# A decoder layer on one core: the first keys and half queries of cross-attention made in self-attention's tail, and the first loads of the split context put in front

## The chip, the core and the metric

The kernel runs on one core of a Trainium2 chip. A core has TensorE (PE in the profile, its weight loads PEld), VectorE (DVE), ScalarE (ACT), GpSimd (POOL) and SyncE (SP), which here only issues transfers. Each engine takes its instructions in order; the engines wait for one another on semaphores. The metric is the device time of one execution in microseconds; lower is better.

## The reference

One decoder layer with norms behind each part, for x of 8 x 112 x 512 and a context of 8 x 375 x 256, all in f32:

```python
x = layernorm(x + self_attention(x))             # 16 heads of 32, band mask, softmax
x = layernorm(x + cross_attention(x, ctx))       # 16 heads of 128
x = layernorm(x + ffn(x))                        # 8 experts, top 2, and a shared one

# cross-attention
q = rmsnorm((x @ Wq).reshape(B, Sq, H, D), gq)
k = rmsnorm((ctx @ Wk).reshape(B, Skv, H, D), gk)
v = (ctx @ Wv).reshape(B, Skv, H, D)
out = softmax(q k^T / sqrt(D)) v                 # per batch and head
return out.reshape(B, Sq, H * D) @ Wo
```

## The kernel before

Matrices are split into a high part in fp32r and a remainder (`_hi`, `_lo`), and each matrix product is three products (`three_products`, lines 84 to 88): high by high, and both mixed ones. Someone has to make each pair: ACT mostly copies the high part, DVE or POOL subtracts to get the remainder.

**Self-attention** (`self_attention`) is one block of instructions. It runs in slots: one slot is one group of four heads (a quad) of one batch, 32 in all (N), and a loop over `SLOTS = N + 9` slots holds the stages of up to ten of them at a time. Slot s makes the scores of u = s, the shift by the row maximum of s on POOL (line 393), the exponentials of s - 1 on ACT (446), the scaling of the probabilities of s - 2 on POOL (374), their turn on TensorE (639), the outputs of s - 3 (631), and the output product of s - 4 into `sa_y_ps`. Four of those end a tile of 128 tokens, which DVE adds to `resid` (525), and after that come the norm (548 to 554, with the powers on POOL, 366 and 368), a turn on TensorE (129), and the copies `xT_hi` (ACT, 134) and `xT_lo` (DVE, 138), from which cross-attention makes its queries. Beside that, slots in `ctx_slots` split the context of one batch each (ACT 474, DVE 565), the last two of them behind slot 31, and at `s == N + 2` POOL makes the remainders of cross-attention's first weights, `wk_lo` and `wq_lo`, and the product of the gains (383 and 388). From slot 32 on no new scores start; that is the tail. At the end of the block all engines meet.

**Cross-attention** (`cross_and_experts`) is the next block. Here a slot is one batch of one pair of heads, 64 in all (`N = PAIRS * B`), and `run_slots` writes the first 12, then a loop over the pairs, then the rest. A slot makes the keys of its batch (`xa_k_ps`), their sums of squares on DVE (1308), the power on POOL (1007 and 1010), `k_hat` (1330 and 1334), and in the next slots the turned keys `kT_hi` (ACT, 1113) and `kT_lo`, scores, exponentials, the turned probabilities, and two slots after its keys the product with the context rows (`context_of`, 1655 to 1660). Queries are made in half queries of 448 tokens by one head (`queries`, `queries_out`), twice two for each pair; `sum_squares` (1640) and `query_scale` (968) give their norm. Slot 0 has, behind its keys, the first two half queries and their sums of squares:

```python
if s == 0:
    queries(0, 0)
    queries(0, 1)
    sum_squares(0, 0)
```

The context rows `xa_nat` (two buffers) of batch u are split in slot u + 1 of the first eight, and stored in `ctx_split`, from where the seven other pairs load them again. `load_nat(b, i, u)` loads those that slot u + 2 multiplies; it waits until the context product of u - 2 is done (`c_ready`). All of it is issued by SP, in one written order. Around the first loads it is:

```python
clear(0)                                   # behind a wait for POOL's zeros in y_sb
sp.wait_ge(sem["nat_0_stored"], 16 * HALF)
sp.wait_ge(sem["nat_1_stored"], 16 * HALF)
load_nat(0, 0, B)
load_nat(1, 0, B + 1)
```

`clear` (854) writes zeros over a part of `sorted_x`, which the experts need much later. POOL makes the zeros in slot 10 (1026). Behind these stands the loop over the pairs, which begins with the loads of pair 2's `wq` and `wk`. Experts follow cross-attention in the same block.

## Time and profile before

| | |
|---|---|
| time, median of 3 runs | 1152.65 us (1150.49 to 1154.57) |
| the profiled execution | 1150.77 us, span 1149.0 us, mean granted TensorE clock 0.961 |
| busy share of the span | TensorE 92%, DVE 61%, ACT 46%, POOL 44% |
| self-attention | to 172.5 us |
| cross-attention | 172.5 us to some 870 us, then the experts |

Times in the profile are counted from the start of the span. The busy share of an engine is an average over stages; which engine or wait sets the pace is read from a stage's own rows. TensorE's clock has two levels, 1.2 and 2.4 GHz; a granted clock of 1.00 is the higher one, and a stretch at 0.75 had half its time at each.

### The profile page before, as it was taken

How to read it: one execution, taken by the hardware profiler on the slowest of the kernel's cores; microseconds unless marked ns; L12 is line 12 of the kernel's file. 1: busy time of each engine (PE TensorE's matmuls, PEld its weight loads, DVE VectorE, ACT ScalarE, POOL GpSimd, SP SyncE). 2: the span in 40 equal slices, each digit the busy share in tenths (PEclk: the TensorE clock that was granted, in tenths of full speed). 3: DMA queues.
4: the chain of work that ended last, by engine and by line, in shares of the span. 5: the costliest groups of instructions: out<-in, count | busy, mean ns of one | idle time of the engine just before them, and what ended most of it. 6: DMA issues, size and time to landing. Idle time of an engine off the chain costs nothing.

```text
span 1149.0 us, 20147 instructions
## 1 busy us (share of the span) xinstructions
PE 1061.6 (92%) x7134; PEld 941.6 (82%) x7134; DVE 703.0 (61%) x1218; ACT 528.1 (46%) x1034; POOL 510.4 (44%) x466
## 2 busy tenths in 40 slices
PE   7979858999499999999999999999988979999997
PEld 6856537899499999999999999999977857777785
DVE  4367872666266666666666666766785444555546
ACT  5344533554145445544545545454542325555510
POOL 0256652844153353353543534533464334444443
PEclk9988988999689999999999999999999999999999
DMA  8001003331322322323322332333320549999932
GB/s 318 11 29 54 2 1 86 136 120 66 126 92 108 102 89 109 105 101 110 105 88 108 115 111 76 111 125 106 133 77 5 192 170 344 382 382 392 341 114 100
DMA packets 44696, 153.45 MB, mean 134 GB/s; under 512 B 3704, under 2 KB 3704, under 8 KB 41568
## 3 DMA queue, kind: packets, MB, share of 16 engines
q1 hardware_dynamic: 42400, 145.38, 35.2%
q0 software_dynamic: 2240, 7.34, 1.9%
q8 instruction: 34, 0.56, 0.2%
q14 instruction: 22, 0.18, 0.0%
HBM read 130.04 MB, written 22.66 MB: 133 GB/s over the span
## 4 chain that ended last, share of the span: by engine, by line
PE 63%; issue 6%; POOL 6%; DVE 4%; ACT 2%; another core or an unknown queue 1%; DMA 1%; POOLq 0%; DVEq 0%; SPq 0%; ACTq 0%
PE ex_raw_ey_ps L1871 5%; PE xa_y_ps L86 5%; PE xa_y_ps L87 4%; PE xa_y_ps L88 4%; PE ex_raw_gu_ps L86 4%; PE xa_k_ps L86 4%; PE ex_raw_gu_ps L88 3%; PE ex_raw_gu_ps L87 3%; PE xa_k_ps L88 3%; PE xa_k_ps L87 3%; PE xa_c_ps L1660 3%; PE xa_turn_ps L1691 3%; PE xa_c_ps L1655 3%; PE xa_c_ps L1656 3%; PE xa_y_ps L1640 3%
## 5 line engine op out<-in xcount | busy, mean ns | idle before, releaser
L1007 POOL TENSOR_TENSOR xa_k_ms<-xa_k_ss,xa_sum_eps 125x6 f32<-125x6 f32 x64 | 12.9, 201 | 279.4 <-DVE xa_k_ss L1308 279.4
L1293 DVE TENSOR_TENSOR xa_kT_lo<-xa_turn_ps,xa_kT_hi 128x750 fp32r<-128x750 f32 x63 | 59.2, 940 | 124.7 <-ACT xa_kT_hi L1113 124.7
L1022 POOL TENSOR_TENSOR xa_probs<-xa_probs,xa_inv_sum 112x750 f32<-112x750 f32 x63 | 97.9, 1554 | 63.5 <-DVE xa_inv_sum L1342 63.5
L86 PE MATMUL xa_k_ps<-land_xa_wk_hi,land_xa_ctx 128*125 128x256 f32 x384 | 114.6, 299 | 2.8 <-PEq L205 1.7
L88 PE MATMUL xa_k_ps<-land_xa_wk_lo,land_xa_ctx 128*125 128x256 f32 x384 | 111.6, 291 | 0.0
L87 PE MATMUL xa_k_ps<-land_xa_wk_hi,land_xa_ctx 128*125 128x256 f32 x384 | 111.5, 290 | 0.0
L1655 PE MATMUL xa_c_ps<-xa_probsT_hi,xa_nat 125*128 125x224 f32 x384 | 94.0, 278 | 18.6 <-DMA xa_nat<-ctx_split 15.9
L1656 PE MATMUL xa_c_ps<-xa_probsT_hi,xa_nat 125*128 125x224 f32 x384 | 93.7, 278 | 0.0
L1655 PEld LDWEIGHTS xa_c_ps<-xa_probsT_hi,xa_nat 125*128 125x128 f32 x384 | 74.9, 195 | 19.8 <-DMA xa_nat<-ctx_split 16.1
L1010 POOL TENSOR_TENSOR xa_k_inv<-xa_k_ms,neg_half 125x6 f32<-125x6 f32 x64 | 84.9, 1326 | 8.4 <-POOL xa_k_ms L1007 6.7
L1109 ACT ACTIVATE xa_k_sq<-xa_k_ps 125x512 f32<-125x512 f32 x64 | 38.3, 598 | 106.4 <-PE xa_k_ps L88 106.4
L1135 ACT ACTIVATE xa_probs<-xa_scores_ps,xa_bias,xa_q_scale 112x375 f32<-112x375 f32 x126 | 82.7, 662 | 8.5 <-DVE xa_bias L1318 5.6
L1129 ACT CAST xa_probsT_hi<-xa_turn_ps 125x672 fp32r<-125x672 f32 x62 | 44.7, 721 | 80.0 <-PE xa_turn_ps L1733 80.0
L86 PEld LDWEIGHTS xa_k_ps<-land_xa_wk_hi,land_xa_ctx 128*125 128x125 f32 x384 | 75.3, 196 | 6.1 <-issue 3.1
L87 PEld LDWEIGHTS xa_k_ps<-land_xa_wk_hi,land_xa_ctx 128*125 128x125 f32 x384 | 75.6, 197 | 2.6
L88 PEld LDWEIGHTS xa_k_ps<-land_xa_wk_lo,land_xa_ctx 128*125 128x125 f32 x384 | 75.3, 196 | 0.0
L1656 PEld LDWEIGHTS xa_c_ps<-xa_probsT_hi,xa_nat 125*128 125x128 f32 x384 | 74.8, 195 | 0.5
L1288 DVE TENSOR_TENSOR xa_cT_lo<-xa_c_ps,xa_cT_hi 128x448 fp32r<-128x448 f32 x61 | 37.9, 621 | 52.9 <-ACT xa_cT_hi L1104 52.9
L1308 DVE TENSOR_REDUCE xa_k_ss<-xa_k_sq 125x6 f32<-125x768 f32 x64 | 60.8, 951 | 14.1 <-ACT xa_k_sq L1117 14.1
L1660 PE MATMUL xa_c_ps<-xa_probsT_lo,xa_nat 125*128 125x224 f32 x384 | 65.3, 279 | 1.3 <-DVE xa_probsT_lo L1324 1.3
L393 POOL TENSOR_TENSOR sa_masked<-sa_masked,sa_row_max 112x448 f32<-112x448 f32 x32 | 30.9, 966 | 77.9 <-DVE sa_row_max L519 77.9
L1104 ACT CAST xa_cT_hi<-xa_c_ps 128x448 fp32r<-128x448 f32 x61 | 32.5, 534 | 68.5 <-PE xa_c_ps L1660 68.5
(324 smaller groups left out, 3304.0 us busy)
## 6 DMA issues: line engine op xcount, KB each, us to landing
xa_nat<-ctx_split SPq DMA_DIRECT2D x56, 750.0 KB
ex_raw_raw<-in_w_units SPq DMA_DIRECT2D x15, 1408.0 KB, 7.4
ex_raw_raw<-in_w_units SPq DMA_DIRECT2D x15, 768.0 KB
land_ex_raw<-in_w_units SPq DMA_DIRECT2D x8, 1408.0 KB, 8.0
land_ex_raw<-in_w_units SPq DMA_DIRECT2D x8, 768.0 KB, 7.4
ctx_split<-xa_nat SPq DMA_DIRECT2D x8, 750.0 KB
sorted_x<-ex_raw_y_sb SPq DMA_DIRECT2D x7, 768.0 KB, 10.6
ex_raw_x_nat<-sorted_x SPq DMA_DIRECT2D x21, 256.0 KB, 8.1
```

Of the source, the lines that this page charges most:

```text
L86: pe.matmul(out, st_hi, mv_hi, start=first, stop=False)
L87: pe.matmul(out, st_lo, mv_hi, start=False, stop=False)
L88: return pe.matmul(out, st_hi, mv_lo, start=False, stop=last)
L1010: pool.tensor_tensor(k_inv[0:KT, :], k_ms[0:KT, :], env["neg_half"][0:KT, 0:2 * KT_N], ALU.pow).then_inc(sem["kinv_done"], 1)
L1022: pool.tensor_tensor(probs[0:T, u % 2], probs[0:T, u % 2], inv_sum[0:T, u % 2, :].unsqueeze(2).broadcast_to([T, 2, KV]), ALU.mult).then_in ...
L1135: act.activation(probs[0:T, u % 2, h, :], scores_ps[0:T, h, 0:KV], ACT.Exp, bias=bias[0:T, u % 2, h:h + 1], scale=q_scale[0:T, u % B // HA ...
L1293: dve.tensor_tensor(kT_lo[:, :, 0:KV], turn_ps[:, :, 0:KV], kT_hi[:, :, 0:KV].bitcast(F32), ALU.subtract).then_inc(sem["kT_lo_done"], 1)
L1308: dve.tensor_reduce(k_ss[0:KT, :], k_sq[0:KT, :].rearrange("p (a d) -> p a d", d=XA_DH), AX_X, ALU.add).then_inc(sem["kss_done"], 1)
L1655: pe.matmul(c_view[:, c], nat[0:KT, u % 2, 0, at], probsT_hi[0:KT, :, cols], start=(t == 0), stop=False)
L1656: pe.matmul(c_view[:, c], nat[0:KT, u % 2, 1, at], probsT_hi[0:KT, :, cols], start=False, stop=False)
L1660: mm = pe.matmul(c_view[:, c], nat[0:KT, u % 2, 0, at], probsT_lo[0:KT, :, cols], start=False, stop=(t == KT_N - 1))
L1871: mm = pe.matmul(ey_ps[:, n % 2, :], hT[:, c * P:(c + 1) * P], raw[u % RING][:, w], start=(c == 0), stop=(c == HC - 1))
```

## The change

Cross-attention's keys of batch 0 and the first two half queries are made at the end of self-attention, in PSUM banks that the scores and the turned probabilities have left; slot 0 of cross-attention is gone, and `run_slots` begins with slot 1. The stages behind self-attention's slot 31 are no longer in the loop but written out one by one, on each engine in its own order. POOL's remainders of `wk` and `wq` and the product of the gains go from the tail into slots 18, 22 and 25. The contexts 4 and 5 are split one slot earlier; 6 and 7 stay in the tail, and their remainders are POOL's instead of DVE's. SP loads the first raw context rows (`nat_raw`) in self-attention, behind the last exponentials. In cross-attention SP's first load from `ctx_split` stands behind the last store and ahead of the clear, and the second is ahead of the clear too. Buffers and semaphores that both blocks use are taken out of cross-attention (`front_views`), on the place of self-attention's `qT`, `kT`, `mask`, `masked` and `V`. No sum and no product is left out or added.

```diff
 def run_slots(eng, slot, head, lag, groups):
-    for s in range(head):
+    for s in range(1, head):
         slot(s, 0)
...
-        ctx_slots = {8: 0, 10: 1, 12: 2, 14: 3, 29: 4, 31: 5, 33: 6, 35: 7}
+        ctx_slots = {8: 0, 10: 1, 12: 2, 14: 3, 28: 4, 30: 5}
...
@@ SP, self-attention
+            sp.wait_ge(sem["exp_done"], N)
+            sp.dma_start(env["nat_raw"][0:KT, 0], ctx_nat[0, :, 0, :]).then_inc(first["nat_raw_0_loaded"], 16)
...
@@ POOL, self-attention: a slot, and behind the loop
-            for s in range(SLOTS):
+            for s in range(N):
                 u = s - 2
...
-                if s == N + 2:
-                    for w in ("wk", "wq"):
...
+                if s == 18:
+                    weights_low("wk")
+                if s == 22:
+                    weights_low("wq")
+                if s == 25:
                     pool.wait_ge(first["gains_loaded"], 16)
...
+            scaled(N - 2)
+            scaled(N - 1)
+            power(TILES - 2)
+            pool.wait_ge(first["kss_done"], 1)
+            pool.tensor_tensor(env["k_ms"][0:KT, :], env["k_ss"][0:KT, :], env["sum_eps"][0:KT, :],
+                               ALU.add).then_inc(first["kms_done"], 1)
+            pool.wait_ge(first["kms_done"], 1)
+            pool.tensor_tensor(env["k_inv"][0:KT, :], env["k_ms"][0:KT, :], half[0:KT, 0:2 * KT_N],
+                               ALU.pow).then_inc(first["kinv_done"], 1)
+            power(TILES - 1)
+            wait(pool, "ln_done", TILES)
+            for k in (6, 7):
...
+                pool.tensor_tensor(ctx[:, k, CC:2 * CC, :], part, ctx[:, k, 0:CC, :].bitcast(F32),
+                                   ALU.subtract).then_inc(sem["ctx_lo_done"], 1)
@@ ACT, behind the loop
+            exponentials(N - 1)
+            outputs_high(N - 3)
+            copy_probsT(N - 2)
+            outputs_high(N - 2)
+            context_high(6)
+            act.wait_ge(first["k_ready"], 2)
+            act.activation(k_sq[0:KT, :].rearrange("p (a n) -> p a n", a=KT_N), k_view, ACT.Square).then_inc(first["k_sq_done"], 2)
+            copy_probsT(N - 1)
+            outputs_high(N - 1)
+            context_high(7)
+            act.wait_ge(first["gain_ready"], 1)
+            queries_out(0)
+            turn_high(act, TILES - 2)
+            queries_out(1)
+            turn_high(act, TILES - 1)
@@ DVE, behind the loop
+            add_output(TILES - 2)
+            sums(N - 1)
+            outputs_low(N - 3)
+            turn_low(dve, TILES - 3)
+            outputs_low(N - 2)
+            means(TILES - 2)
+            dve.wait_ge(first["k_sq_done"], 2)
+            dve.tensor_reduce(env["k_ss"][0:KT, :], k_sq[0:KT, :].rearrange("p (a d) -> p a d", d=XA_DH), AX_X,
+                              ALU.add).then_inc(first["kss_done"], 1)
+            normalise(TILES - 2)
+            outputs_low(N - 1)
+            add_output(TILES - 1)
+            means(TILES - 1)
+            dve.wait_ge(first["kinv_done"], 1)
+            dve.tensor_tensor(k_hat[0:KT, :].rearrange("p (a h d) -> p a h d", a=KT_N, h=2),
...
+            normalise(TILES - 1)
+            dve.wait_ge(first["gain_ready"], 1)
+            queries_low(0)
+            turn_low(dve, TILES - 2)
+            queries_low(1)
+            turn_low(dve, TILES - 1)
@@ TensorE, behind the loop
+            outputs(N - 3)
+            first_keys((0,))
+            turn_probs(N - 2)
+            output_product(N - 4)
+            outputs(N - 2)
+            first_keys((1, 2))
+            turn_probs(N - 1)
+            output_product(N - 3)
+            outputs(N - 1)
+            output_product(N - 2)
+            output_product(N - 1)
+            first_queries(0)
+            turn(pe, TILES - 2)
+            first_queries(1)
+            turn(pe, TILES - 1)
@@ SP, cross-attention
-            load_raw(0)
             load_raw(1)
...
+            sp.wait_ge(sem["nat_0_stored"], 16 * HALF)
+            load_nat(0, 0, B)
             sp.dma_start(gate_w, gateT).then_inc(xs["gate_loaded"], 16)
             sp.dma_start(gate_b, gate_bias.partition_broadcast(P)).then_inc(xs["gate_loaded"], 16)
+            sp.wait_ge(sem["nat_1_stored"], 16 * HALF)
+            load_nat(1, 0, B + 1)
             sp.wait_ge(xs["consts_set"], 1)
             clear(0)
-            sp.wait_ge(sem["nat_0_stored"], 16 * HALF)
-            sp.wait_ge(sem["nat_1_stored"], 16 * HALF)
-            load_nat(0, 0, B)
-            load_nat(1, 0, B + 1)
@@ TensorE, cross-attention
-                if s == 0:
-                    queries(0, 0)
-                    queries(0, 1)
-                    sum_squares(0, 0)
...
+            sum_squares(0, 0)
             run_slots(pe, slot, HEAD, 0, PAIRS)
```

`first_keys(tiles)` makes six products for each tile of 125 keys into a bank of `sa_scores_ps`, `first_queries(h)` makes the 12 of half query h, and `queries_out(h)` and `queries_low(h)` read it out as in cross-attention's own.

## Rows read from the trace of the kernel before

**Rows 1.** The page: engines; groups (busy, mean ns, idle before, its releaser).

```profile
PE 1061.6 (92%) x7134; PEld 941.6 (82%) x7134; DVE 703.0 (61%) x1218; ACT 528.1 (46%) x1034; POOL 510.4 (44%) x466
...
L1655 PE MATMUL xa_c_ps<-xa_probsT_hi,xa_nat 125*128 125x224 f32 x384 | 94.0, 278 | 18.6 <-DMA xa_nat<-ctx_split 15.9
...
L1308 DVE TENSOR_REDUCE xa_k_ss<-xa_k_sq 125x6 f32<-125x768 f32 x64 | 60.8, 951 | 14.1 <-ACT xa_k_sq L1117 14.1
```

**Rows 2.** Stretches: length, busy PE, PEld, DVE, ACT, POOL, clock, DMA share, GB/s.

```profile
150.00:173.00 23.00, 11.73 (x84) 7.23 (x83) 16.65 (x30) 7.58 (x16) 12.64 (x15) 0.75 0.00 0
...
400.00:800.00 400.00, 397.06 (x2935) 379.93 (x2934) 269.71 (x448) 199.55 (x410) 175.09 (x151) 0.99 0.30 103
```

**Rows 3.** Timeline of self-attention's tail: start, duration, engine, line, operation.

```profile
160.61 1.28 POOL L383 TENSOR_TENSOR land_xa_wk_lo<-land_xa_wk_raw,land_xa_wk_hi 128x512 fp32r<-128x512 f32 x1
...
161.85 2.56 POOL L383 TENSOR_TENSOR land_xa_wq_lo<-land_xa_wq_raw,land_xa_wq_hi 128x1024 fp32r<-128x1024 f32 x1
162.10 3.10 DVE L565 TENSOR_TENSOR land_xa_ctx<-sa_xT_raw,land_xa_ctx 128x750 fp32r<-128x750 f32 x1
...
163.21 0.40 PE L88 MATMUL sa_y_ps<-sa_qk_lo,sa_oT_hi 128*128 128x512 f32 x1
...
166.33 0.92 DVE L565 TENSOR_TENSOR land_xa_ctx<-sa_xT_raw,land_xa_ctx 128x750 fp32r<-128x750 f32 x1
```

**Rows 4.** Timeline of cross-attention's slot 0 and the first product of slot 1.

```profile
172.53 0.55 PE L86 MATMUL xa_k_ps<-land_xa_wk_hi,land_xa_ctx 128*125 128x256 f32 x1 [1.73 <-PEq L205]
...
180.11 0.63 ACT L1092 ACTIVATE xa_qT_hi<-xa_y_ps,gain 128x448 fp32r<-128x448 f32 x1 [2.98 <-PE xa_y_ps L88]
...
181.28 0.68 DVE L1273 SCALAR_TENSOR_TENSOR xa_qT_lo<-xa_y_ps,gain,xa_qT_hi 128x448 fp32r<-128x448 f32 x1 [0.34 <-ACT xa_q_sq L1096]
...
186.74 1.70 PE L1640 MATMUL xa_y_ps<-ones,xa_q_sq 128*112 128x1 f32 x16 [1.97 <-DVE xa_qT_lo L1273]
...
188.30 0.36 PE L86 MATMUL xa_k_ps<-land_xa_wk_hi,land_xa_ctx 128*125 128x256 f32 x1
```

**Rows 5.** Chain that ended last: start, time a query or key product adds.

```profile
177.82 0.37 PE xa_y_ps L86
...
179.00 0.20 PE xa_y_ps L87
...
249.77 0.12 PE xa_k_ps L87
```

**Rows 6.** Timeline of self-attention's slot 19: POOL's scaling and TensorE's turn.

```profile
111.43 1.15 POOL L374 TENSOR_TENSOR sa_probs<-sa_probs,sa_inv_sum 112x448 f32<-112x448 f32 x1
...
112.67 0.59 PE L639 MATMUL sa_probsT_ps<-ident,sa_probs 112*112 112x112 f32 x4
```

**Rows 7.** Timeline around the first loads from `ctx_split` (SPq: SP's queue).

```profile
259.74 10.68 SPq L840 DMA_DIRECT2D ctx_split<-xa_nat  x2
...
269.27 0.50 PE L1660 MATMUL xa_c_ps<-xa_probsT_lo,xa_nat 125*128 125x224 f32 x3
...
291.84 0.53 POOL L1026 MEMSET ex_raw_y_sb<- 128x512 f32 x1
...
292.92 2.10 SPq L845 DMA_DIRECT2D xa_nat<-ctx_split  x2
...
305.01 0.56 PE L1655 MATMUL xa_c_ps<-xa_probsT_hi,xa_nat 125*128 125x224 f32 x1 [15.92 <-DMA xa_nat<-ctx_split]
```

**Rows 8.** Timeline of ACT: its key copy in slots 10, 11, 18 and 19.

```profile
284.00 0.79 ACT L1113 CAST xa_kT_hi<-xa_turn_ps 128x750 fp32r<-128x750 f32 x1
...
312.44 0.79 ACT L1113 CAST xa_kT_hi<-xa_turn_ps 128x750 fp32r<-128x750 f32 x1
...
388.35 0.79 ACT L1113 CAST xa_kT_hi<-xa_turn_ps 128x750 fp32r<-128x750 f32 x1
...
397.54 0.79 ACT L1113 CAST xa_kT_hi<-xa_turn_ps 128x750 fp32r<-128x750 f32 x1
```

**Rows 9.** Stretch in which one load from `ctx_split` runs alone (columns as rows 2).

```profile
309.20:318.00 8.80, 8.80 (x52) 8.40 (x52) 5.15 (x8) 4.03 (x8) 1.53 (x2) 0.86 0.32 124
```

More of the change, by code:

```diff
@@ L468, in _ @@
                 if s in ctx_slots:
[L469 to L474 removed]
+                    context_high(ctx_slots[s])
                 if s in (17, 21):
@@ new lines, in context_low, with queries_low @@
+            def context_low(k):
+                part, _ = ctx_part(k)
+                wait(dve, "ctx_hi_done", k + 1)
+                dve.tensor_tensor(ctx[:, k, CC:2 * CC, :], part, ctx[:, k, 0:CC, :].bitcast(F32),
+                                  ALU.subtract).then_inc(sem["ctx_lo_done"], 1)
+            def queries_low(h):
+                dve.wait_ge(first["q_sq_done"], h + 1)
+                dve.scalar_tensor_tensor(out=qT_lo[:, h, 0:HT], in0=q_view[h], scalar=env["gain"][:, 0:1],
+                                         in1=qT_hi[:, h, 0:HT].bitcast(F32), op0=ALU.mult,
+                                         op1=ALU.subtract).then_inc(first["q_lo_done"], 1)
@@ new lines, in _ @@
+            for s in range(N):
+                u = s
+                wait(dve, "scores_ready", u + 1)
+                wait(dve, "exp_done", u - 1)
+                dve.tensor_tensor(masked[0:T, u % 2], scores_ps[0:T, :, 0:T], mask[0:T],
+                                  ALU.add).then_inc(sem["masked_done"], 1)
+                wait(dve, "masked_done", u + 1)
+                wait(dve, "shifted_done", u - 1)
+                dve.tensor_reduce(row_max[0:T, u % 2, :], masked[0:T, u % 2], AX_X, ALU.max).then_inc(sem["max_ready"], 1)
@@ new lines, in _, with scores @@
+            wait(pe, "consts_set", 8)
+            def scores(u):
+                b, q = divmod(u, QUADS)
+                wait(pe, "proj_copied", max(4, proj_done(q, b // HALF)))
+                wait(pe, "masked_done", u)
+                cols = slice(b * T, (b + 1) * T)
+                for r in range(QUAD):
+                    rows = slice(r * SA_DH, (r + 1) * SA_DH)
+                    mm = pe.matmul(scores_ps[0:T, r, 0:T], qT[rows, q, cols], kT[rows, q, cols], start=True, stop=True)
+                mm.then_inc(sem["scores_ready"], 1)
@@ new lines, in outputs @@
+            def outputs(u):
+                b, q = divmod(u, QUADS)
+                wait(pe, "probsT_copied", u + 1)
+                wait(pe, "v_copied", b + 1)
+                wait(pe, "oT_lo_done", u)
+                for r in range(QUAD):
+                    head = q * P + r * SA_DH
+                    mm = pe.matmul(o_ps[r * SA_DH:(r + 1) * SA_DH, 0:T], V[0:T, b % 3, head:head + SA_DH],
+                                   probsT[0:T, u % 2, r * T:(r + 1) * T], start=True, stop=True)
+                mm.then_inc(sem["o_ready"], 1)
@@ new lines, in first_keys @@
+            def first_keys(tiles):
+                pe.wait_ge(first["wk_lo_done"], 1)
+                wait(pe, "ctx_lo_done", 1)
+                wait(pe, "masked_done", N)
+                for t in tiles:
+                    cols = slice(t * KT, (t + 1) * KT)
+                    for c in range(CC):
+                        mm = three_products(pe, k_view[:, t, :], ctx[:, 0, c, cols], ctx[:, 0, CC + c, cols],
+                                            env["wk_hi"][:, c, :], env["wk_lo"][:, c, :], c == 0, c == CC - 1)
+                mm.then_inc(first["k_ready"], 1)
@@ new lines, in first_queries @@
+            def first_queries(h):
+                pe.wait_ge(first["wq_lo_done"], 1)
+                wait(pe, "turn_lo", HALF)
+                wait(pe, "masked_done", N)
+                if h == 1:
+                    wait(pe, "probsT_copied", N)
+                w = slice(h * XA_DH, (h + 1) * XA_DH)
+                for c in range(DC):
+                    mm = three_products(pe, q_view[h], env["wq_hi"][:, c, w], env["wq_lo"][:, c, w],
+                                        xT_hi[:, c, 0:HT], xT_lo[:, c, 0:HT], c == 0, c == DC - 1)
+                mm.then_inc(first["q_ready"], 1)
@@ L641, in _ @@
+            for s in range(N):
+                scores(s)
+                if s >= 3:
+                    outputs(s - 3)
+                if s >= 2:
+                    turn_probs(s - 2)
                 t = ends_tile(s - 8)
```

286 lines of the change are left out of this document (137 added, 149 removed).

## The prediction

> **What bounds the kernel now.** I read the page first, then stretches of the span, the timeline where TensorE is not busy, and last the stretches by DMA. The page has TensorE busy for 1061.6 of 1149.0 us [rows 1]. Between 400 and 800 us it is busy 397.06 of 400 at a granted clock of 0.99 [rows 2], so nothing that only frees another engine is worth anything there. Time can come only from stretches where TensorE stands still, and the change touches two of them. The first is self-attention's tail and cross-attention's opening. From 150 to 173 us TensorE is busy 11.73 of 23.00 us at a clock of 0.75 [rows 2]; self-attention's last output product ends at 163.61 [rows 3] and cross-attention's first keys start at 172.53 [rows 4], 8.92 us apart, and nearly all of it goes to the last tile's norm and turn. Slot 0 of cross-attention then makes the keys of batch 0, half queries 0 and 1 and their sums of squares in series, and slot 1 starts only at 188.30 [rows 4]. The second is one wait of 15.92 us for `ctx_split` that ends at 305.01 [rows 7]; the page has 15.9 us of such waits in all [rows 1]. It is no slow transfer: the two loads are issued at 292.92, right behind the clear, which SP may issue only after POOL's memset of 291.84; the last store had been issued some 22 us earlier [rows 7].
>
> **1. POOL's subtractions move into the loop.** `wk_lo` (1.28 us) and `wq_lo` (2.56) [rows 3] go behind POOL's shift in slots 18 and 22, and the product with the gains into slot 25. Behind the shift in POOL's queue stands the scaling of probabilities. In slot 19 it ends at 111.43 + 1.15 = 112.58 and TensorE's turn starts at 112.67 [rows 6]: there is no slack. The same holds four slots later (124.98 + 1.15 = 126.13 against 126.18), so the pattern occurs twice. TensorE works in order, so scores and the next mask move too, and the slots that follow are filled with products of values. Nothing gives the time back. Slot 19 costs about 1.3. In slot 22 DVE's normalisation stands beside `wq_lo`. A DVE subtraction that takes 0.92 took 3.10 and ended only when POOL's `wq_lo` and the gain behind it were done [rows 3]; I let DVE wait likewise, which makes slot 23 2.6 late, not 2.2. I take +3.9, with ends 0 (the tail's slack takes it all) and 5.2 (the sum, 3.84, and 1.4 of lower clock after the longer stops). The gain's product has the time of a later wait; I cost it at nothing, and it would be under 1 us.
>
> The Trainium skill's page "SBUF — State Buffer", section "Who interferes with whom", says that a DVE instruction with two SBUF inputs, or in a mode with two ports, and a GpSimd instruction that reads SBUF exclude one another for the whole instruction. By it the remainders read from PSUM would not be touched, only the normalisation; the term would be 3.9 by the rule and 3.3 if the two only shared. The 3.10 us row bears it out.
>
> **2. The tail by hand.** On TensorE come 18 products of keys (0.12 each, 2.2 us in all) [rows 5], before the last output product. On DVE comes a sum of 0.95 [rows 1] ahead of the last remainder, on ACT squares over the same columns, which I count alike, ahead of the copy of the last probabilities. That is 4.1 us. Off the path go what stood in the same places: ACT's and DVE's split of the contexts 6 and 7, and the collision of 3.10 - 0.92 = 2.2 us [rows 3]. DVE's two remainders go to POOL, behind its last power, where each takes some 1.9 us (1.28 for 512 columns [rows 3], here 750); both fit under the queries, and if they didn't, the block would end that much later. I let the last output product be 0.6 late. Behind it, TensorE makes 12 products of 0.20 [rows 5], turns tile 5 (four products of 128 columns, 0.6 by the same row), and makes 12 more: 5.4 us. Under those runs tile 6's norm, which the old tail waited for. Then come the read-out of the second half query, 180.11 to 181.96, 1.85 [rows 4], and tile 6's remainder, 0.7 like the query's: together 8.0, and with 0.3 to the next block 8.3 against 8.92 before. So -0.6 + 0.6 = 0 at full clock. At half clock a query product is 0.37 [rows 5]: 24 x 0.17 = 4.1 more, and the keys 1.7. The tail's clock was 0.75 [rows 2], but the gaps in which it fell are now filled; I take a quarter of the 4.1: +1.0, with ends -1.5 (the 0.6, and the hidden part of the collision) and +5.8.
>
> **3. Cross-attention opens with slot 1.** Of 172.53 to 188.30, 15.77 us, what is left is the 16 small sums, 1.70 [rows 4], and some 0.2 to start. That is -13.9. The ends are -14.1 and -12.8 (the sums at half clock). The first raw context is loaded in self-attention now; the second is still issued where the block starts and is used in slot 2, so it has slot 0's 15.8 us less, and slot 1 and the sums, some 9 us, remain. A load of twice its size takes 8.8 [rows 9], so I see no wait.
>
> **4. The load stands ahead of the clear.** Between ACT's key copies of slots 10 and 11 lie 312.44 - 284.00 = 28.44 us; the same two places one pair later lie 397.54 - 388.35 = 9.19 apart [rows 8]. What goes is 19.25: the wait, and 3.3 in which TensorE ran slowly behind it. Is the load early enough? SP issues its last two stores from 259.74 to 270.42 [rows 7]; the load also wants context 6, done at 269.77 [rows 7]. So it goes out at about 270.5 instead of 292.92. One load takes 8.8 us at a DMA share of 0.32 [rows 9]. Alone it lands at 279.3; behind the last store, which moves as much, at 270.5 + 17.6 = 288.1; TensorE comes to it at 305.01 - 15.92 = 289.09 [rows 7]. No wait either way, though the margin can be 1 us. The second load wants context 7 and is wanted by context 9, one slot later in both, so it has about the same time and nothing in front of it but the first. The clear and pair 2's weights still stand behind POOL's memset, at the same place in the slots as before, and ahead of two row loads fewer. I take -19.2, with ends -20.2 and -12 (7 us of wait stay).
>
> **Sum.** 3.9 + 1.0 - 13.9 - 19.2 = -28.2. The profiled execution took 1150.77 us, 1.77 around its span and 1.88 under the median of 1152.65, so 1122.6 on its own footing; I say 1123.
>
> **The rivals.** *Transfers run one after another and later.* The share of 0.32 says that one row load leaves two thirds of the DMA engines idle [rows 9], but it doesn't say that the next one may have them. If they queue, and a load takes the 12.1 us that the first one took from 292.92 to 305.01 [rows 7], the first lands at 279.3 + 12.1 = 291.4, 2.3 late, and the load for slot 12, behind the clear and two weights, about as much; with the clock that falls behind a wait, +5: 1128. Chance 0.15. The Trainium skill's page "DMA: Bandwidth & Descriptors", section "Why a DMA increments its semaphore by 16 and not by 1", says that a transfer runs on as many engines, at most 16, as divide its outermost sizes: 125 rows would go on 5 of 16, the lowest, and so all of them on the same 5. The share of 0.32 agrees (5/16 is 0.31). By the rule the load does queue behind the store, and only its length decides.
>
> *The tail is long.* TensorE runs at half clock through keys and queries, and the loop loses 5.2: +4.8 + 1.3 + 1: 1130. For it speaks 0.75 [rows 2], against it the closer order. 0.17.
>
> *The loop loses nothing.* POOL's added work is taken up by waits in the slots behind: -4 to -5, 1118. Against it the zero slack [rows 6]. 0.13.
>
> *Slower.* A mechanism that ends there must cost 28 us: the granted clock. The stops that are removed are also rests. If the mean clock fell from the 0.961 of this run (the table above) so far that 1061.6 us of TensorE work grew by more than 28.2, below 0.961 x 1061.6 / 1089.8 = 0.936, the kernel would end slower than 1150.8; at 0.93 it would take 1158. Against it: 400 us at 397.06 busy and 0.99 [rows 2]. 0.03. *It does nothing*: slot 1 waits for another input and the wait for the load moves to slot 11 or 12 whole: 1150. 0.02.
>
> **How the numbers follow.** My forecast has 0.50 with 1119 to 1127 of its own. Rivals above it reach 1128 to 1130, the two together 1133; the one below reaches 1118, with the better end of the tail 1115. So the range is 1115 to 1133. Faster by over 0.3% (3.5 us, about what this measurement can tell from no change): 0.95; within 0.02; slower 0.03.
>
> **What would show it.** Right, if slot 1's keys start near 179; no TensorE wait for `ctx_split` longer than 2 us is left, with slots 10 and 11 some 9 us apart; the last scores of self-attention start near 154.3, not 150.43; TensorE is busy through most of the stretch between the last product and the block's end. Wrong, if the load is issued at 270 and still waited for, if POOL's queue holds up the tail's last power, or if cross-attention's first slots grow by what was taken from slot 0.

## The result and the profile after

The changed kernel takes 1119.17 us (median of 10 runs, 1115.08 to 1125.36) beside 1155.76 us (10 runs) for the kernel before on the same chip: a ratio of 0.9689, 95% interval 0.9652 to 0.9726. Two more series of the same two kernels gave 0.9729 (0.9690 to 0.9768) and 0.9742 (0.9710 to 0.9775). The forecast was 1123.

The profiled execution of the changed kernel took longer than any of these ten: 1128.92 us, span 1127.2, mean granted clock 0.965. Two further profiled executions of the same program, from the later series, have spans of 1120.2 (clock 0.975) and 1121.8 (0.968). They stand beside it wherever a stretch differs from one execution to the next.

First the page of the changed kernel: TensorE's busy time, and the group that answers to the one with the load's wait in [rows 1].

```profile
PE 1064.8 (94%) x7134; PEld 943.0 (84%) x7134; DVE 701.8 (62%) x1215; ACT 527.2 (47%) x1033; POOL 512.0 (45%) x468
...
L1821 PE MATMUL xa_c_ps<-xa_probsT_hi,xa_nat 125*128 125x224 f32 x384 | 93.0, 276 | 2.7 <-ACT xa_probsT_hi L1301 2.7
```

TensorE does the same work in a span 22 us shorter, and the 15.9 us behind a DMA are gone. Next, stretches of the changed kernel (length, busy PE, PEld, DVE, ACT, POOL, clock, DMA share, GB/s): the last scores of self-attention to the block's end; that end to slot 1's first keys; key copy 10 to 11; the steady part.

```profile
163.70:182.80 19.10, 16.14 (x122) 12.42 (x121) 13.23 (x26) 9.37 (x20) 10.72 (x12) 0.99 0.06 21
...
182.80:185.30 2.50, 2.00 (x16) 2.03 (x17) 0.03 (x1) 0.00 (x0) 0.14 (x2) 0.81 0.23 50
...
279.86:289.06 9.20, 9.20 (x73) 8.94 (x72) 6.60 (x11) 4.84 (x10) 4.26 (x5) 1.00 0.24 92
...
400.00:800.00 400.00, 397.43 (x2961) 380.61 (x2960) 271.72 (x451) 200.90 (x413) 171.99 (x151) 1.00 0.31 107
```

And one stretch of the kernel before, the same two key copies [rows 8]:

```profile
284.00:312.44 28.44, 12.52 (x73) 12.07 (x73) 6.60 (x11) 4.85 (x11) 4.42 (x5) 0.64 0.35 112
```

The same 73 products took 12.52 us of work at a clock of 0.64 in 28.44 us, and take 9.20 us at 1.00 now. So the wait cost its 15.92 us and 3.3 more in which TensorE ran slowly. In the tail TensorE was busy 11.73 of 23.00 us at 0.75 [rows 2]; now it is busy 16.14 of 19.10 at 0.99.

Every profile can be cut at the same nine points: the start and the end, DVE's masks of slots 0, 18 and 31 of self-attention, and ACT's key copies 1, 10, 11 and 64 of cross-attention. In the table each column is the time between two of them in us; "clock" is TensorE's granted clock between masks 18 and 31. The experiments' names are explained below.

| kernel | to mask 0 | masks 0-18 | masks 18-31 | clock | mask 31 to copy 1 | copies 1-10 | 10-11 | 11-64 | to the end | span |
|---|---|---|---|---|---|---|---|---|---|---|
| before | 24.5 | 84.7 | 43.1 | 0.96 | 39.9 | 91.9 | 28.4 | 543.0 | 293.6 | 1149.0 |
| changed | 25.9 | 87.0 | 51.4 | 0.80 | 25.2 | 90.4 | 9.2 | 538.1 | 300.0 | 1127.2 |
| changed, again (e1) | 26.2 | 86.4 | 47.3 | 0.96 | 24.5 | 88.7 | 9.2 | 542.4 | 295.6 | 1120.2 |
| changed, third (e9) | 24.6 | 84.6 | 49.5 | 0.86 | 25.3 | 90.3 | 9.2 | 541.4 | 296.9 | 1121.8 |
| loads only (e2) | 26.3 | 84.8 | 43.0 | 0.96 | 40.3 | 88.7 | 9.2 | 541.3 | 296.2 | 1129.7 |
| old load order (e3) | 26.7 | 86.0 | 48.8 | 0.93 | 24.4 | 88.8 | 28.5 | 541.4 | 293.0 | 1137.5 |
| POOL in loop only (e4) | 26.1 | 84.9 | 49.7 | 0.86 | 38.3 | 90.3 | 28.4 | 540.8 | 292.5 | 1151.0 |
| ahead of shift (e5) | 26.1 | 86.4 | 42.8 | 0.96 | 23.8 | 90.3 | 9.2 | 542.4 | 295.5 | 1116.5 |
| ahead of shift, again (e10) | 26.7 | 87.0 | 44.8 | 0.89 | 25.3 | 90.3 | 9.2 | 541.4 | 294.6 | 1119.3 |
| queries in opening (e6) | 26.1 | 86.5 | 47.3 | 0.96 | 36.3 | 90.3 | 9.2 | 541.3 | 297.1 | 1134.1 |
| halves behind shift (e7) | 25.7 | 86.5 | 45.9 | 0.96 | 25.9 | 88.7 | 9.2 | 542.5 | 294.0 | 1118.5 |
| subtractions twice (e8) | 24.6 | 84.8 | 53.1 | 0.84 | 25.4 | 90.3 | 9.2 | 543.8 | 294.4 | 1125.6 |

Three columns move with the change, and by terms of their own: masks 18 to 31 lose, the way to the first key copy and the step from copy 10 to 11 gain. The others differ between executions of one program too, by 2 us or, copies 11 to 64 and the stretch to the end, by 4 (538.1 and 542.4, 300.0 and 295.6).

**Where the loop loses.** The timeline of the changed kernel at slots 18, 19, 22 and 23: DVE's normalise of a tile, POOL's subtractions, POOL's scaling of slot 23, and the two turns of TensorE that wait for a scaling.

```profile
115.02 1.70 DVE L618 TENSOR_SCALAR resid<-resid,ln_mv,ln_rstd 128x512 f32<-128x512 f32 x1
115.16 1.28 POOL L398 TENSOR_TENSOR land_xa_wk_lo<-land_xa_wk_raw,land_xa_wk_hi 128x512 fp32r<-128x512 f32 x1
117.57 0.60 PE L767 MATMUL sa_probsT_ps<-ident,sa_probs 112*112 112x112 f32 x4 [1.10 <-POOL sa_probs L391]
...
132.15 2.66 DVE L618 TENSOR_SCALAR resid<-resid,ln_mv,ln_rstd 128x512 f32<-128x512 f32 x1
132.16 2.36 POOL L398 TENSOR_TENSOR land_xa_wq_lo<-land_xa_wq_raw,land_xa_wq_hi 128x1024 fp32r<-128x1024 f32 x1
134.48 1.11 POOL L391 TENSOR_TENSOR sa_probs<-sa_probs,sa_inv_sum 112x448 f32<-112x448 f32 x1
135.65 0.59 PE L767 MATMUL sa_probsT_ps<-ident,sa_probs 112*112 112x112 f32 x4 [2.15 <-POOL sa_probs L391]
...
137.87 0.73 PE L747 MATMUL sa_scores_ps<-sa_kT,sa_qT 32*112 32x112 f32 x8
```

The scaling stands behind the subtraction in POOL's queue, and TensorE waits 1.10 and 2.15 us for it where [rows 6] have no wait. The normalise starts beside each subtraction and ends only behind it: 1.70 and 2.66 us, where the tile of slot 26 takes 0.52. The last row is what follows the second stop: the scores take 0.73 us, the clock having fallen; ahead of that stop (132.71) they took 0.46.

**What the tail looks like now**, from the last scores to slot 1's keys:

```profile
163.70 0.54 PE L747 MATMUL sa_scores_ps<-sa_kT,sa_qT 32*112 32x112 f32 x8
...
174.72 0.39 PE L88 MATMUL sa_y_ps<-sa_qk_lo,sa_oT_hi 128*128 128x512 f32 x1
...
178.41 3.12 POOL L437 TENSOR_TENSOR land_xa_ctx<-sa_xT_raw,land_xa_ctx 128x750 fp32r<-128x750 f32 x2 [0.66 <-DVE resid L618]
...
182.15 0.68 DVE L138 TENSOR_TENSOR xT_lo<-sa_proj_ps,xT_hi 128x512 fp32r<-128x512 f32 x1
183.30 2.15 PE L1806 MATMUL xa_y_ps<-ones,front_q_sq 128*112 128x1 f32 x16 [2.44 <-PEq L216]
...
185.31 0.56 PE L86 MATMUL xa_k_ps<-land_xa_wk_hi,land_xa_ctx 128*125 128x256 f32 x1
```

From the last scores to the block's end (182.15 + 0.68 = 182.83) it is 19.1 us, with 18 key and 24 query products more than before, when it was 21.8 (150.43 to 172.20). Counted from mask 31 it is 18.5 in each of the three profiles and was 20.0. From the block's end to slot 1's keys it is 2.5 us, where 172.20 to 188.30 [rows 4] was 16.1.

**The load.** SP's queue, POOL's memset and the first product that needs the load:

```profile
255.58 10.69 SPq L1016 DMA_DIRECT2D ctx_split<-xa_nat  x2
266.39 0.76 SPq L1021 DMA_DIRECT2D xa_nat<-ctx_split  x1
...
277.84 0.76 SPq L1021 DMA_DIRECT2D xa_nat<-ctx_split  x1
...
284.78 0.28 PE L1821 MATMUL xa_c_ps<-xa_probsT_hi,xa_nat 125*128 125x224 f32 x1
...
287.70 0.53 POOL L1199 MEMSET ex_raw_y_sb<- 128x512 f32 x1
```

The first load goes out behind the last store and 21 us ahead of the memset that held it before [rows 7]. It has 18.4 us until TensorE comes to it, and TensorE waits for nothing there. It needs most of that time: by the trace's records of its semaphore it landed at 281.35, 15.0 us behind its issue and 3.4 us ahead of TensorE. The last store (landed at 275.08), this load and the second (287.28) move 750 KB each and land some 6 us apart, and all the while the DMA share (last but one) stays at that of one transfer:

```profile
266.40:284.80 18.40, 18.40 (x137) 17.68 (x137) 11.27 (x19) 8.37 (x16) 6.41 (x7) 1.00 0.32 116
```

### The profile page after: what moved, and what is told of

Its sections match the earlier page's. It is cut to its first block, busy times and chain, and to the rows that moved or that the text cites. A ratio compares the mean times of both kernels' runs of the same rounds, so it can differ in the third digit from the quotient of the medians.

```text
span 1127.2 us, 20151 instructions
## 1 busy us (share of the span) xinstructions
PE 1064.8 (94%) x7134; PEld 943.0 (84%) x7134; DVE 701.8 (62%) x1215; ACT 527.2 (47%) x1033; POOL 512.0 (45%) x468
## 4 chain that ended last, share of the span: by engine, by line
PE 63%; issue 6%; POOL 6%; DVE 5%; ACT 2%; another core or an unknown queue 2%; POOLq 0%; DVEq 0%; ACTq 0%
PE ex_raw_ey_ps L2034 5%; PE xa_y_ps L86 5%; PE xa_y_ps L88 4%; PE xa_y_ps L87 4%; PE ex_raw_gu_ps L86 3%; PE xa_k_ps L86 3%; PE ex_raw_gu_ps L88 3%; PE ex_raw_gu_ps L87 3%; PE xa_k_ps L88 3%; PE xa_k_ps L87 3%; PE xa_c_ps L1826 3%; PE xa_c_ps L1821 3%; PE xa_c_ps L1822 3%; PE xa_turn_ps L1857 3%; PE xa_turn_ps L1899 3%
## 5 line engine op out<-in xcount | busy, mean ns | idle before, releaser
L1180 POOL TENSOR_TENSOR k_ms<-k_ss,sum_eps 125x6 f32<-125x6 f32 x63 | 12.6, 200 | 249.6 <-DVE k_ss L1477 249.6
L86 PE MATMUL xa_k_ps<-land_xa_wk_hi,land_xa_ctx 128*125 128x256 f32 x378 | 110.6, 293 | 0.9 <-DVE front_k_hat L1503 0.6
L87 PE MATMUL xa_k_ps<-land_xa_wk_hi,land_xa_ctx 128*125 128x256 f32 x378 | 107.8, 285 | 0.0
L88 PE MATMUL xa_k_ps<-land_xa_wk_lo,land_xa_ctx 128*125 128x256 f32 x378 | 107.8, 285 | 0.0
L1183 POOL TENSOR_TENSOR k_inv<-k_ms,neg_half 125x6 f32<-125x6 f32 x63 | 83.4, 1324 | 8.3 <-POOL k_ms L1180 6.6
L1281 ACT ACTIVATE front_k_sq<-xa_k_ps 125x512 f32<-125x512 f32 x63 | 37.7, 598 | 98.9 <-PE xa_k_ps L88 98.9
L86 PEld LDWEIGHTS xa_k_ps<-land_xa_wk_hi,land_xa_ctx 128*125 128x125 f32 x378 | 72.1, 191 | 3.5 <-issue 0.9
L87 PEld LDWEIGHTS xa_k_ps<-land_xa_wk_hi,land_xa_ctx 128*125 128x125 f32 x378 | 72.1, 191 | 2.5
L88 PEld LDWEIGHTS xa_k_ps<-land_xa_wk_lo,land_xa_ctx 128*125 128x125 f32 x378 | 72.0, 190 | 0.0
L410 POOL TENSOR_TENSOR sa_masked<-sa_masked,sa_row_max 112x448 f32<-112x448 f32 x32 | 30.8, 964 | 86.4 <-DVE sa_row_max L643 86.4
L1477 DVE TENSOR_REDUCE k_ss<-front_k_sq 125x6 f32<-125x768 f32 x63 | 59.9, 951 | 8.3 <-ACT front_k_sq L1289 8.3
L1483 DVE TENSOR_REDUCE xa_row_max<-xa_scores_ps 112x2 f32<-112x750 f32 x63 | 58.5, 929 | 0.0
```

The costliest lines, as they stand in the source:

```text
L86: pe.matmul(out, st_hi, mv_hi, start=first, stop=False)
L87: pe.matmul(out, st_lo, mv_hi, start=False, stop=False)
L88: return pe.matmul(out, st_hi, mv_lo, start=False, stop=last)
L1183: pool.tensor_tensor(k_inv[0:KT, :], k_ms[0:KT, :], env["neg_half"][0:KT, 0:2 * KT_N], ALU.pow).then_inc(sem["kinv_done"], 1)
L1477: dve.tensor_reduce(k_ss[0:KT, :], k_sq[0:KT, :].rearrange("p (a d) -> p a d", d=XA_DH), AX_X, ALU.add).then_inc(sem["kss_done"], 1)
L1483: dve.tensor_reduce(row_max[0:T, u % 2, :], scores_ps[0:T, :, 0:KV], AX_X, ALU.max).then_inc(sem["max_done"], 1)
```

## The experiments

Kernels e1, e2, e4 and e5 were timed on one chip beside the kernel before (median 1152.15 us), e3, e6, e7 and e8 on a second (1153.24), e9 and e10 on a third (1147.39).

**Changed again (e1) and third (e9).** The changed kernel, nothing edited.

> The changed kernel once more, unaltered, as the yardstick for the other runs. In the profile of the changed kernel the last scores of self-attention start at 163.70 us against 150.43 before, 13.3 us late, and the experts take 6.4 us longer at a granted clock of 0.96 instead of 0.99. Theory A (the sum): loads -19.2, opening -13.6, tail -2.6, loop +4; so about 31 us below the kernel before, and what that one profile lost beyond +4 in the loop and 6.4 in the experts was low clock of one execution: a second profile has the last scores within 5 us of 150.43 and the experts near 302 us. Rival B: the loop's 13 us belong to the kernel: the last scores start near 163 again.

> The changed kernel itself once more, beside the next one on the same chip, so that the two can be compared directly: a ratio to before of 0.969 to 0.973 as in its two earlier series.

1121.74 us, ratio 0.9729 (0.9690 to 0.9768), and 1118.20 us, 0.9742 (0.9710 to 0.9775), a little above the expected 0.973. The table shows what repeats: 25 us to the first copy and 9.2 us from copy 10 to 11, each time. The loop does not: 47.3, 49.5 and 51.4 us. The last scores of e1 start at 158.10, 7.7 us later than before, so neither mark was met (within 5, near 163); the stretch to the end is back at 295.6, as theory A has it.

**Loads only (e2).** The kernel before, with SP's new order alone:

```diff
+sp.wait_ge(sem["nat_0_stored"], 16 * HALF)
+load_nat(0, 0, B)
 sp.dma_start(gate_w, gateT).then_inc(xs["gate_loaded"], 16)
...
+sp.wait_ge(sem["nat_1_stored"], 16 * HALF)
+load_nat(1, 0, B + 1)
 sp.wait_ge(xs["consts_set"], 1)
 clear(0)
-sp.wait_ge(sem["nat_0_stored"], 16 * HALF)
-sp.wait_ge(sem["nat_1_stored"], 16 * HALF)
-load_nat(0, 0, B)
-load_nat(1, 0, B + 1)
```

> The kernel before with nothing but the first two loads from ctx_split moved ahead of the gate's loads and the clear. Theory A: 19.2 us less (1131.5 on the profile's footing, ratio 0.983), no wait for xa_nat longer than 1 us, slots 10 and 11 9.2 us apart. Rival: the stop also let the clock or the weights of pair 2 catch up, and 5 to 8 us come back in slots 11 to 13: 11 to 14 us less, ratio 0.988 to 0.990.

1134.00 us, ratio 0.9842 (0.9816 to 0.9869): 18 us less than the kernel before beside it, near theory A's 19.2 and not the rival's 11 to 14. Its stretch around copies 10 and 11 (columns as above) has no gap on TensorE:

```profile
270.00:300.00 30.00, 30.00 (x220) 28.86 (x221) 20.42 (x35) 15.32 (x31) 11.95 (x13) 1.00 0.41 142
```

**Old load order (e3).** The changed kernel with the same lines turned back.

> The changed kernel with SyncE's loads of context back in the order of before (the clear of GpSimd first, then both first loads). Theory A (the term of the prediction): the 15.9 us wait in front of cross-attention's slot 10 comes back and nothing else moves, so it stands 18 to 20 us behind the changed kernel, near 1139, a ratio to before of 0.986 to 0.990; its distance from slot 10 to slot 11 is 28 us again instead of 9. Theory B: with the opening 14 us shorter the slots come earlier, but the loads hang on GpSimd's clear, which stands where it stood; the wait grows to some 30 us, the gain of the opening is lost and it stands at 0.999 to 1.003. Theory C: the order alone was worth less inside the changed kernel than alone, since the first loads now meet other transfers: 10 to 15 us behind the changed kernel, 0.981 to 0.985.

1139.28 us, ratio 0.9886 (0.9840 to 0.9932), 17 to 21 us behind the three medians of the changed kernel. The step from copy 10 to 11 is 28.5 us again. SP issues both loads at 283.61, and TensorE stands:

```profile
283.61 2.10 SPq L1021 DMA_DIRECT2D xa_nat<-ctx_split  x2
...
296.34 0.55 PE L1821 MATMUL xa_c_ps<-xa_probsT_hi,xa_nat 125*128 125x224 f32 x1 [16.57 <-DMA xa_nat<-ctx_split]
```

Theory A holds; theory C's 10 to 15 us are too few. The wait did not grow with the shorter opening (16.57 us against 15.92 [rows 7]): POOL's memset stands in the stream of the slots and came earlier with them, so theory B, which had it fixed, falls. With e2 the order of the loads is shown to be worth 18 us alone and 17 to 21 inside the whole, and 19.2 and 19.3 us between copies 10 and 11.

**POOL in the loop only (e4).** The kernel before, with POOL's three instructions moved and nothing else:

```diff
-                if s == N + 2:
-                    for w in ("wk", "wq"):
...
+                if s in (18, 22):
+                    w = "wk" if s == 18 else "wq"
+                    pool.wait_ge(first[w + "_hi_done"], 1)
+                    pool.tensor_tensor(env[w + "_lo"], env[w + "_raw"], env[w + "_hi"].bitcast(F32),
+                                       ALU.subtract).then_inc(first[w + "_lo_done"], 1)
+                if s == 25:
...
```

> The kernel before with nothing but POOL's subtractions wk_lo and wq_lo behind the shift of slots 18 and 22 and the gains in slot 25. Theory A: the loop loses 3.9 us and the tail gets back 2.2 (DVE's context remainder no longer stands behind POOL): +1.7, ratio 1.0015, last scores at 154.3. Rival B: the stops of TensorE in slots 19 and 23 also lower its clock in the slots behind, and the loop loses 10 to 13: +8 to +11, ratio 1.007 to 1.010. Rival C: POOL's work is hidden, -2, ratio 0.998.

1155.97 us, ratio 1.0052 (1.0018 to 1.0086): this part alone makes the kernel slower. Masks 18 to 31 take 6.6 us more, and 1.6 come back in the tail, where DVE's remainder takes 0.91 to 0.93 us each time instead of once 3.10 [rows 3]. The 3.8 us lie between theory A's 1.7 and theory B's 8 to 11; theory C's gain is ruled out. The rows at slot 18 are those of the whole change:

```profile
113.09 1.70 DVE L553 TENSOR_SCALAR resid<-resid,ln_mv,ln_rstd 128x512 f32<-128x512 f32 x1
113.23 1.28 POOL L389 TENSOR_TENSOR land_xa_wk_lo<-land_xa_wk_raw,land_xa_wk_hi 128x512 fp32r<-128x512 f32 x1
```

**Ahead of the shift (e5, e10).** The changed kernel with the subtractions ahead of the shift, the second in two halves:

```diff
                 if t is not None:
                     power(t)
+                if s == 18:
+                    weights_low("wk")
+                if s in (22, 26):
+                    part = slice(0, 2) if s == 22 else slice(2, 4)
...
                 wait(pool, "max_ready", u + 1)
...
-                if s == 18:
-                    weights_low("wk")
-                if s == 22:
-                    weights_low("wq")
```

> The changed kernel with POOL's subtractions ahead of the shift instead of behind it, where POOL waits 1.4 to 1.5 us for the row maximum in slots 18 and 22: wk_lo in slot 18, and wq_lo in two halves of 1.2 us in slots 22 and 26. Theory A: the 3.9 us come back against the changed kernel (ratio to before lower by 0.0034). Rival B: 8 to 12 us come back (lower by 0.007 to 0.010). Rival C: nothing, the same within 1 us.

> The variant with GpSimd's subtractions ahead of the shift, the second cut in two, once more beside the changed kernel. Theory A (the loop's slip of 4 to 8 us behind slot 18 is on the path to the end, and this order takes it away): 3 to 6 us under the changed kernel of the same series, a ratio to before of 0.965 to 0.969. Theory B (the slip is partly given back behind the loop, where less late work meets the same tail): within 2 us of the changed kernel.

1118.97 us, ratio 0.9709 (0.9684 to 0.9734), and 1119.12 us, 0.9734 (0.9705 to 0.9762). The loop loses nothing at a clock of 0.96 (42.8 us), 1.7 at 0.89. The timeline of e5 says why: POOL still waits 2.06 us for DVE's maximum behind the first subtraction, and the normalise, which now comes behind the pieces and not beside them, is back at 0.52 twice (0.76 behind the third). There is no room for more: behind the second piece POOL's shift starts at 127.26, 0.13 us later, and behind the third at once.

```profile
110.49 1.27 POOL L398 TENSOR_TENSOR land_xa_wk_lo<-land_xa_wk_raw,land_xa_wk_hi 128x512 fp32r<-128x512 f32 x1
113.83 0.93 POOL L419 TENSOR_TENSOR sa_masked<-sa_masked,sa_row_max 112x448 f32<-112x448 f32 x1 [2.06 <-DVE sa_row_max L648]
...
114.58 0.52 DVE L623 TENSOR_SCALAR resid<-resid,ln_mv,ln_rstd 128x512 f32<-128x512 f32 x1
```

Against the changed kernel in the same series the medians are 2.8 us lower (e5, between theories A and C) and 0.9 us higher (e10: theory B's line; theory A's 3 to 6 us did not come), and the intervals overlap both times. So the stretch is mended, and whether the time is better is not settled.

**Halves behind the shift (e7).** As e5, but all three pieces behind the shift:

```diff
                 if s == 18:
                     weights_low("wk")
-                if s == 22:
-                    weights_low("wq")
+                if s in (22, 26):
+                    part = slice(0, 2) if s == 22 else slice(2, 4)
...
```

> The changed kernel with the second of GpSimd's two subtractions cut in two, of 512 columns each, behind the shift of slots 22 and 26, the first left behind the shift of slot 18. It lies between the changed kernel (whole, behind the shift) and the variant with halves ahead of the shift, and tells size from place. Theory A (the place decides: behind the shift a subtraction meets VectorE's normalise of a tile, which runs 1.7 to 2.7 us instead of 0.52, and pushes the scaling back): the loop's slip to slot 31 stays at 5 us or more, within 1 us of the changed kernel in all. Theory B (the length decides: only the subtraction of 1024 columns is longer than the slack of a slot): the slip falls to 1 to 3 us, and the time by 3 to 5 us.

1121.91 us, ratio 0.9720 (0.9681 to 0.9758). At a clock of 0.96 masks 18 to 31 take 45.9 us: 2.8 over before, against 4.2 for the whole subtraction (e1, 0.96 too) and -0.3 for e5. So cutting it saves 1.4, and the place 3.1 more; neither theory alone. The 2.8 lie in theory B's range, but the time did not fall (0.9720, the changed kernel 0.9689 to 0.9742), and the three normalises beside a subtraction are all long, as in theory A:

```profile
114.37 1.71 DVE L623 TENSOR_SCALAR resid<-resid,ln_mv,ln_rstd 128x512 f32<-128x512 f32 x1
129.07 1.58 DVE L623 TENSOR_SCALAR resid<-resid,ln_mv,ln_rstd 128x512 f32<-128x512 f32 x1
143.42 1.70 DVE L623 TENSOR_SCALAR resid<-resid,ln_mv,ln_rstd 128x512 f32<-128x512 f32 x1
```

What cutting saves is clock. Behind the whole subtraction TensorE stops for 2.14 us (e1), behind the half for 1.05. The step from mask 23 to 24, behind that stop, first in e1 and then in e7 (columns as above, the clock third from the end):

```profile
131.99:136.59 4.60, 3.67 (x27) 2.82 (x27) 2.12 (x6) 1.59 (x3) 2.73 (x3) 0.63 0.00 0
...
130.58:133.70 3.12, 2.20 (x27) 1.69 (x27) 2.12 (x7) 1.74 (x4) 2.64 (x3) 1.00 0.00 0
```

It takes 4.55 to 4.60 us at 0.62 or 0.63 in e1, e3, e4, e6 and e9 alike, so this fall comes with the longer stop. The steps behind the stops of 1.05 to 1.10 us stay at 1.00.

**Subtractions twice (e8).** The changed kernel, each subtraction made twice over:

```diff
-                if s == 18:
-                    weights_low("wk")
-                if s == 22:
-                    weights_low("wq")
+                if s in (18, 22):
+                    w = "wk" if s == 18 else "wq"
...
+                    pool.tensor_tensor(env[w + "_lo"], env[w + "_raw"], env[w + "_hi"].bitcast(F32),
+                                       ALU.subtract).then_inc(first["twice"], 1)
+                    pool.wait_ge(first["twice"], 1 if s == 18 else 2)
+                    weights_low(w)
```

> The changed kernel with each of GpSimd's two subtractions of cross-attention's first weights made twice over, one behind the other, in slots 18 and 22. Doubled cost. Theory A (the prediction's term: GpSimd is late by what a subtraction takes beyond its slack, 3.9 us in all for both): another 1.2 and 2.4 us on GpSimd, both with no slack left, so the slip of the loop grows by 3.6 us, to some 10. Theory B (VectorE stands for as long as GpSimd works beside its normalise, and TensorE's granted clock falls while it waits, so that more is lost than the lengths): the slip grows by 6 us or more, to 12 or above, with stretches at half clock in slots 19 to 24. Theory C (what slips in the loop is given back at the tail, which does not wait for it): no more than 1.5 us in all.

1128.91 us, ratio 0.9777 (0.9735 to 0.9820). Masks 18 to 31 take 10.0 us more than before, 3.6 more than in e9 at about the same clock (0.84 and 0.86). That is theory A's sum; theory B's 6 us did not come. DVE's normalise ends 0.28 us behind the first of the two and does not wait for the second:

```profile
111.53 1.69 DVE L621 TENSOR_SCALAR resid<-resid,ln_mv,ln_rstd 128x512 f32<-128x512 f32 x1
111.66 1.28 POOL L416 TENSOR_TENSOR land_xa_wk_lo<-land_xa_wk_raw,land_xa_wk_hi 128x512 fp32r<-128x512 f32 x1
113.02 1.33 POOL L398 TENSOR_TENSOR land_xa_wk_lo<-land_xa_wk_raw,land_xa_wk_hi 128x512 fp32r<-128x512 f32 x1
...
127.43 2.65 DVE L621 TENSOR_SCALAR resid<-resid,ln_mv,ln_rstd 128x512 f32<-128x512 f32 x1
127.44 2.36 POOL L416 TENSOR_TENSOR land_xa_wq_lo<-land_xa_wq_raw,land_xa_wq_hi 128x1024 fp32r<-128x1024 f32 x1
129.88 2.41 POOL L398 TENSOR_TENSOR land_xa_wq_lo<-land_xa_wq_raw,land_xa_wq_hi 128x1024 fp32r<-128x1024 f32 x1
```

Theory C falls: the loop is 7.2 us longer than in e7 of the same series, the way from mask 31 to the first copy no shorter (25.4 against 25.9), and the median is 7.0 us higher.

**Queries in the opening (e6).** The changed kernel with the first two half queries back in cross-attention, the keys left in the tail:

```diff
@@ TensorE, self-attention's tail
-            first_queries(0)
             turn(pe, TILES - 2)
-            first_queries(1)
             turn(pe, TILES - 1)
...
@@ TensorE, cross-attention
+            queries(0, 0)
+            queries(0, 1)
             sum_squares(0, 0)
```

> The changed kernel with the first two quads of queries (24 products with their squares and halves) back in cross-attention's opening; the keys and the whole order by hand stay in the tail. Theory A: the tail's queries cost nothing, since they stand behind waits for the last tile's norm that TensorE would spend idle; moved back they cost their 6 to 8 us of products and halves between the block's end and slot 1: +6 to +8 against the changed kernel, a ratio to before of 0.978 to 0.981, and the block itself ends no more than 1 us earlier. Theory B: they only change place: the tail ends some 5 us earlier and the opening begins as much later, no more than 2 us in all, 0.972 to 0.975.

1134.75 us, ratio 0.9826 (0.9785 to 0.9866). Both theories miss the price: from mask 31 to the first key copy it is 36.3 us, 11.0 to 11.8 more than with the queries in the tail. The timeline of TensorE: last turns of self-attention, first product of each half query, sums, slot 1's keys.

```profile
170.46 0.60 PE L129 MATMUL sa_proj_ps<-ident,resid 128*128 128x128 f32 x4
174.59 1.09 PE L129 MATMUL sa_proj_ps<-ident,resid 128*128 128x128 f32 x4 [3.53 <-DVE xT_lo L138]
177.40 0.71 PE L86 MATMUL xa_y_ps<-xT_hi,land_xa_wq_hi 128*128 128x448 f32 x1 [1.73 <-PEq L216]
...
183.59 0.45 PE L86 MATMUL xa_y_ps<-xT_hi,land_xa_wq_hi 128*128 128x448 f32 x1 [2.10 <-DVE front_qT_lo L1436]
...
189.80 2.28 PE L1802 MATMUL xa_y_ps<-ones,front_q_sq 128*112 128x1 f32 x16 [1.97 <-DVE front_qT_lo L1436]
191.94 0.56 PE L86 MATMUL xa_k_ps<-land_xa_wk_hi,land_xa_ctx 128*125 128x256 f32 x1
```

```profile
177.40:191.90 14.50, 10.43 (x40) 8.96 (x41) 1.37 (x2) 2.13 (x4) 0.10 (x2) 0.74 0.46 136
```

Theory A is right in kind: the block ends only 1.3 us earlier without them (17.2 us behind mask 31, 18.5 in e1). Without queries to make, TensorE stands 3.53 us in the tail, and the turn behind it takes 1.09 us instead of 0.60. In the opening both halves use one PSUM tile, so TensorE waits 2.10 and 1.97 us for the read-outs, and the whole runs at 0.74. In the tail each half has a bank of its own. With e4 this divides the 14.6 to 15.4 us between mask 31 and the first copy, if the parts add up: 1.6 for the collision of DVE and POOL, some 2 for the keys and the order by hand together (no run parts them), 11 to 12 for the queries.

## Why the prediction was right, and where its terms were off

The time came as forecast, 1123 against 1119, 1122 and 1118, and the gain came from the two places that were named. The terms, by the table:

*The load, -19.2.* Measured -19.2 between copies 10 and 11 in each of nine profiles with the new order, with no wait left; -18 in the time of e2. Of the rival in which transfers queue and the load comes late, the first half is borne out: store and loads land one behind another at a share of 0.32. The second is not: the load took 15.0 us from its issue, where 17.6 were allowed, and was there 3.4 us early. The stretch [rows 9] from which the 8.8 us of one load were read does not hold one load alone: at 124 GB/s it moved 1.09 MB, a load is 750 KB, and the one before landed only at 311.24.

*The opening, -13.9.* Measured 16.1 to 2.5, so -13.6. e6 shows that the queries carry it; the keys, which give the change its first name, carry some 2 us together with the order by hand.

*The tail, +1.0: the step that failed.* It came out at -1.5 (mask 31 to the block's end, 20.0 before and 18.5 now), the good end of its range. The walk itself holds: from the end of the last output product to the next block 175.11 to 183.30 is 8.2, forecast 8.3. What was mis-sized is the quarter of half clock, and the last output product. The clock of 0.75 [rows 2] belonged to the gaps, and with the gaps filled the stretch runs at 0.99, so the +1.0 was nothing. The output product was let 0.6 late and ended 0.6 early (10.8 us behind mask 31, 11.4 before). By the experiments the block's end gains 1.9 by the end of the collision (e4; 2.2 was forecast), 0.9 by the order with the keys in it (e6 against e4), and pays 1.3 for the queries (e1 against e6). The rival of a long tail is refuted. TensorE is busy 5.75 of the 7.72 us between the last product and the block's end, as forecast.

*The loop, +3.9: right in its mechanism, and too small in all.* At the clock of before (0.96) masks 18 to 31 lose 4.2 (e1), and e8 adds 3.6 for 3.7 us of subtractions. The 1.4 us of slower running behind the longer stop, which the forecast had only in its far end, came with the whole subtraction in e1, e3, e4, e6 and e9 alike (see e7). But e9 loses 6.4 and the first profile 8.3, past that end of 5.2, because the clock there is 0.86 and 0.80: the step from mask 21 to 22 takes 5.77 and 6.48 us at 0.70 and 0.51, against 4.19 at 1.00 in e1. The rival in which the loop loses nothing is refuted by e4. That DVE's normalise would stand beside `wq_lo` was forecast, slot 23 being 2.6 late: it takes 2.66, and the masks of slots 22 to 25 lose 2.9 (e1; 3.6 but for a slow step of the kernel before, 4.28 us at 0.77 from mask 24 to 25). That the one of slot 18 stands too, 1.70, was missed; slots 18 to 20 lose 1.1 all the same (e1), where 1.3 was forecast. The delays alone, without the 1.4 for the clock, are then some 3.3 us (1.1 + 3.6 - 1.4), less than the 3.9. The Trainium skill's page "SBUF — State Buffer", section "Who interferes with whom", excludes a DVE instruction in a mode with two ports and a GpSimd one from each other. That the normalise is in such a mode no run here shows; its rows agree with it, as the long ones end 0.28 and 0.29 us behind the subtraction. By the page the one that issues first holds the ports; DVE's row starts 0.14 us ahead (115.02 against 115.16), and yet DVE is the one that stands. Whether the starts of the rows are the issue that is meant stays open, as POOL's rows are rough.

That the sum came so close is in part luck: the tail gave 2.5 us more than forecast, and the loop and stretches that have nothing to do with the change took most of that back. In e1 the columns against before are +1.7, +1.7, +4.2, -15.4, -3.2, -19.2, -0.6 and +2.0, together -28.8; forecast were -28.2. The +1.7 of masks 0 to 18, the -3.2 and the +2.0 belong to no part of the change: e9 has -0.1 in the first; the -3.2 stands in e2, which has the loads alone, and -3.1 in e3, which has all but them; e3 has -0.6 in the last.

*What would show it* listed two starts that came late: slot 1's keys near 179 (185.31, 180.43 in e1) and the last scores near 154.3 (163.70, 158.10 in e1). Both are late by the loop's excess and by the stretches ahead of it. The forecast slower through a lower clock went the other way: the clock rose (below).

Open: why the clock falls in some executions and not in others of one program at places that are not right behind a moved subtraction, as from mask 21 to 22 above. The kernel before has such a step (0.77, above), and so has e10 (5.65 us at 0.70 from mask 25 to 26, against 4.07 in e5). Nothing here was tried on it.

## What to carry to other kernels

Look for a stretch where the busiest engine stands behind a serial chain of others, and move there whatever work has its inputs ready, with a buffer of its own for each piece: the same 24 products with their read-outs cost 11 to 12 us more in the opening than between the waits of the tail, where they lengthen the block by 1.3. Before an instruction is put "into the slack" of an off-path engine, see on which side of that engine's own wait it stands: ahead of the wait for the maximum the subtractions cost the loop nothing (e5), behind it they delayed the next instruction in the queue and blocked the vector engine as well. A load can be late by its place in the issuing queue and not by its length; here the row above it in the queue named what it waited for.
